# The first normalising of three groups moved from VectorE to GpSimd

## What was changed

`norm1` is defined on GpSimd too, with the same operands and the same waits, and works there for groups one to three; VectorE's does nothing for these, so it works only for group 0. In GpSimd's list of a period, `norm1` of a tile follows at once on its `var1`. The steps that stay in VectorE's list as `+norm1` issue nothing. All lists of GpSimd, ScalarE, TensorE and VectorE have new orders; some steps moved from the head of the period to the end of the first list and of the period.

```diff
         GPSIMD_PERIOD = """
-            var2.1 var2.2 var2.3 var2.4 quant1.0 quant1.1 quant1.2 diag.0 quant1.3 quant1.4 diag.1 +var1.0
-            +residual.0 diag.2 +var1.1 +residual.1 +var1.2 +var1.3 +var1.4 quant2.0 diag.3 quant2.2 quant2.4
-            +residual.2 +residual.3 +var2.0 +residual.4
+            quant1.2 quant1.3 quant1.4 +var1.0 +norm1.0 +var1.1 +norm1.1 +var1.2 +norm1.2 +residual.0 +var1.3
+            +norm1.3 diag.3 +var1.4 +norm1.4 quant2.0 quant2.2 quant2.4 +residual.1 +diag.0 +diag.1 +residual.2
+            +var2.0 +var2.1 +residual.3 +var2.2 +residual.4 +diag.2 +var2.3 +var2.4 +quant1.0 +quant1.1
         """
...
+            def norm1(g, t):
+                if g == 0:
+                    return
+                r = ROWS[t]
+                pool.wait_ge(S["rstd1"], upto("rstd1", g, t + 1))
+                if t >= 2:
+                    pool.wait_ge(S["xnt_filled"], upto("xnt_filled", g, t - 1))
+                elif g:
+                    pool.wait_ge(S["xnt_filled"], upto("xnt_filled", g - 1, TILES - 1 + t))
+                pool.tensor_scalar(xn1[0:r, t % 2, :], h0[0:r, g % 2, t, :], mv1[0:r, t, 0:1], small1[0:r, 0, t:t + 1],
+                                  ALU.subtract, ALU.mult).then_inc(S["xn1"], 1)
+
...
         VECTOR_PERIOD = """
-            hidden.2 conv.0 conv.1 conv_b.0 +embed.0 +stats1.0 +mean1.0 conv_b.1 +var1.0 conv.2 +embed.1 +norm1.0
-            +stats1.1 hidden.3 +mean1.1 hidden.4 conv_b.2 +var1.1 conv.3 +embed.2 +norm1.1 +stats1.2 conv_b.3
-            +mean1.2 conv.4 +var1.2 hidden.5 absmax.1 +norm1.2 hidden.6 +embed.3 absmax.2 +stats1.3 conv_b.4
-            conv.5 +mean1.3 conv_b.5 +embed.4 +var1.3 +stats1.4 +mean1.4 +var1.4 +norm1.3 hidden.7 +norm1.4
...
+            norm2.4 peak2.4 scale1.1 invert1.1 factor1.1 hidden.0 conv.0 +embed.0 +stats1.0 hidden.1 +mean1.0
+            conv_b.0 +var1.0 hidden.2 conv.1 +embed.1 +stats1.1 +mean1.1 hidden.3 +var1.1 conv_b.1 conv.2 hidden.4
+            +embed.2 conv_b.2 +stats1.2 absmax.1 +mean1.2 conv.3 +var1.2 absmax.2 conv_b.3 +embed.3 hidden.5
+            +stats1.3 hidden.6 +mean1.3 conv.4 +var1.3 conv.5 conv_b.4 +embed.4 +stats1.4 conv_b.5 +mean1.4
+            +var1.4 hidden.7 absmax.3 conv.6 conv_b.6 conv.7 conv_b.7 absmax.4 absmax.5 absmax.6 absmax.7 scale2.0
...
             def norm1(g, t):
+                if g:
+                    return
                 r = ROWS[t]
                 dve.wait_ge(S["rstd1"], upto("rstd1", g, t + 1))
                 if t >= 2:
```

More of the change, by code:

```diff
@@ L418, in build @@
         GPSIMD_FIRST = """
-            var1.0 var1.1 var1.2 var1.3 var1.4 residual.0 residual.1 var2.0 residual.2 residual.3 residual.4
+            var1.0 var1.1 var1.2 var1.3 var1.4 residual.0 residual.1 residual.2 residual.3 var2.0 residual.4
+            var2.1 diag.0 var2.2 var2.3 var2.4 diag.1 quant1.0 quant1.1 diag.2
         """
         GPSIMD_PERIOD = """
-            var2.1 var2.2 var2.3 var2.4 quant1.0 quant1.1 quant1.2 diag.0 quant1.3 quant1.4 diag.1 +var1.0
-            +residual.0 diag.2 +var1.1 +residual.1 +var1.2 +var1.3 +var1.4 quant2.0 diag.3 quant2.2 quant2.4
-            +residual.2 +residual.3 +var2.0 +residual.4
+            quant1.2 quant1.3 quant1.4 +var1.0 +norm1.0 +var1.1 +norm1.1 +var1.2 +norm1.2 +residual.0 +var1.3
+            +norm1.3 diag.3 +var1.4 +norm1.4 quant2.0 quant2.2 quant2.4 +residual.1 +diag.0 +diag.1 +residual.2
+            +var2.0 +var2.1 +residual.3 +var2.2 +residual.4 +diag.2 +var2.3 +var2.4 +quant1.0 +quant1.1
         """
         GPSIMD_LAST = """
-            var2.1 var2.2 diag.0 var2.3 var2.4 quant1.0 quant1.1 quant1.2 quant1.3 quant1.4 diag.1 diag.2 diag.3
-            quant2.0 quant2.2 quant2.4
+            quant1.2 quant1.3 quant1.4 diag.3 quant2.0 quant2.2 quant2.4
         """
@@ L501, in quant2 @@
                         .then_inc(S["q2_pool"], 1)
-            run(dict(diag=diagonals, var1=rstd1, quant1=quant1, quant2=quant2, residual=residual, var2=rstd2), GPSIMD_FIRST, GPSIMD_PERIOD, GPSIMD_LAST)
+            run(dict(norm1=norm1, diag=diagonals, var1=rstd1, quant1=quant1, quant2=quant2, residual=residual, var2=rstd2), GPSIMD_FIRST, GPSIMD_PERIOD, GPSIMD_LAST)
         SCALAR_FIRST = """
             pixels.0 pixels.1 unfold.1 pixels.2 pixels.3 pixels.4 pixels.5 unfold.3 pixels.6 pixels.7 pixels.8
[L508 to L512, removed]
+            pixels.9 pixels.10 pixels.11 turn1.0 turn1.1 keep_vals.0 keep_vals.1 turn1.2 qk.0 qk.1 qk.2
+            keep_vals.2 qk.3 turn1.3 turn1.4 keep_vals.3 keep_vals.4 exp.0 qk.4 qk.5 exp.1 turn_probs.0 exp.2 qk.6
+            turn_probs.1 qk.7 exp.3 raise_weights.0 raise_weights.1 turn_probs.2 turn_out.0 raise_weights.2
+            turn_probs.3 exp.4 exp.5 turn_out.1 raise_weights.3 turn_out.2 turn_weights.0 turn_probs.4
+            turn_probs.5 turn_out.3 exp.6 turn_out.4 turn_probs.6 turn_weights.1
         """
@@ L515, in build @@
             exp.7 turn_out.5 turn_probs.7 turn_out.6 turn_out.7 +pixels.0 +pixels.1 +pixels.2 +pixels.3 +pixels.4
[L516 to L522, removed]
+            +pixels.5 +pixels.6 +pixels.7 scaled1.0 scaled1.1 scaled1.2 +pixels.8 scaled1.3 scaled1.4 turn_quant.0
+            +pixels.9 turn_quant.1 turn_quant.2 +pixels.10 +pixels.11 rbc.0 hidden.0 hidden.1 silu.0 hidden.2
+            hidden.3 +turn1.0 silu.1 hidden.4 +turn1.1 silu.2 load_silu.0 +keep_vals.0 hidden.5 hidden.6 silu.3
+            silu.4 +turn1.2 silu.5 +keep_vals.1 +turn1.3 hidden.7 +keep_vals.2 +turn1.4 silu.6 +keep_vals.3 silu.7
+            +qk.0 +qk.1 +keep_vals.4 +qk.2 +qk.3 +qk.4 +qk.5 quant2.1 +qk.6 +qk.7 quant2.3 quant2.5 +exp.0
+            +turn_probs.0 +exp.1 +turn_probs.1 +exp.2 +turn_probs.2 +exp.3 +turn_out.0 +exp.4 +turn_probs.3
+            +turn_out.1 +turn_out.2 +exp.5 +turn_probs.4 +exp.6 +turn_probs.5 +turn_out.3 +turn_out.4
             +turn_probs.6
@@ L525, in build @@
         SCALAR_LAST = """
-            exp.7 turn_out.5 turn_probs.7 turn_out.6 load_silu.0 turn_out.7 scaled1.0 scaled1.1 scaled1.2
-            scaled1.3 scaled1.4 turn_quant.0 turn_quant.1 turn_quant.2 rbc.0 hidden.1 hidden.3 silu.0 silu.1
-            silu.2 hidden.5 silu.3 silu.4 hidden.7 silu.5 silu.6 silu.7 quant2.1 quant2.3 quant2.5
+            exp.7 turn_out.5 turn_probs.7 turn_out.6 turn_out.7 scaled1.0 scaled1.1 scaled1.2 scaled1.3 scaled1.4
+            turn_quant.0 turn_quant.1 turn_quant.2 rbc.0 hidden.1 load_silu.0 silu.0 hidden.3 silu.1 silu.2 silu.3
+            hidden.5 silu.4 hidden.7 silu.5 silu.6 silu.7 quant2.1 quant2.3 quant2.5
         """
@@ L695, in build @@
             pixels.0 pixels.1 table.0 table.1 table.2 pixels.2 wpt.0 pixels.3 wpt.1 pixels.4 wpt.2 pixels.5
[L696 to L703, removed]
+            patch.0 pixels.6 pixels.7 warm.1 pixels.8 patch.1 pixels.9 pixels.10 warm.2 pixels.11 patch.2 biases.0
+            turn1.0 turn1.1 vals.0 patch.3 turn1.2 vals.1 patch.4 turn1.3 vals.2 qk.0 qk.1 qk.2 qk.3 turn1.4
@@ new lines, in build @@
+            scores.0 vals.3 vals.4 scores.1 scores_b.1 qk.4 qk.5 scores.2 turn_probs.0 scores_b.2 qk.6 values.0
+            scores.3 turn_probs.1 scores_b.3 qk.7 turn_out.0 values.1 w_scale.0 scores.4 scores_b.4 turn_probs.2
+            out_bias.0 scores.5 scores_b.5 turn_probs.3 values.2 turn_out.1 scores.6 scores_b.6 turn_probs.4
+            turn_weights.0 turn_out.2 values.3 project.0 turn_weights.1 values.4 turn_probs.5 scores.7 turn_out.3
+            scores_b.7 values.5 turn_out.4 turn_probs.6 project.1 turn_weights.2 values.6 turn_out.5 turn_probs.7
@@ L704, in build @@
+            turn_weights.3 project.2 turn_out.6 values.7
         """
         TENSOR_PERIOD = """
[L706 to L714, removed]
@@ L715, in build @@
-            +turn_probs.3 +scores.6 +turn_out.2 +scores_b.6 +values.3 +turn_probs.4 +project.0 +values.4
-            +turn_probs.5 +scores.7 +turn_out.3 +scores_b.7 +values.5 +turn_out.4 +turn_probs.6 +project.1
-            +values.6 +turn_out.5 +turn_probs.7
+            project.3 turn_out.7 +pixels.0 project.4 +pixels.1 +pixels.2 +pixels.3 +pixels.4 +pixels.5 +pixels.6
+            +pixels.7 row_scale1.0 +pixels.8 row_scale1.1 +pixels.9 row_scale1.2 turn_quant.0 +pixels.10
+            row_scale1.3 turn_quant.1 +pixels.11 turn_quant.2 row_scale1.4 expand.0 +patch.0 expand.1 expand.2
@@ new lines, in build @@
+            +patch.1 expand.3 expand.4 +turn1.0 +patch.2 expand.5 +turn1.1 +vals.0 +patch.3 expand.6 +turn1.2
+            +vals.1 +patch.4 +turn1.3 expand.7 +vals.2 +turn1.4 +vals.3 +vals.4 +qk.0 +qk.1 +qk.2 turn_max.0 +qk.3
+            +qk.4 row_scale2.0 row_scale2.1 row_scale2.2 row_scale2.3 row_scale2.4 +qk.5 +qk.6 +qk.7 down.0 down.1
+            +scores.0 down.2 down.3 down.4 down.5 down.6 down.7 +scores.1 +scores_b.1 +turn_probs.0 +scores.2
+            +scores_b.2 +values.0 +scores.3 +turn_probs.1 +scores_b.3 +scores.4 +values.1 +turn_probs.2
@@ L718, in build @@
```

(51 more changed lines are left out.)

## The program it belongs to

```python
h = tokens(x) + position                     # 64 x 37 x 256
h = h + attention(layernorm(h))              # the first normalising
h = h + feed_forward(layernorm(h))
def layernorm(x):
    return (x - mean(x)) / sqrt(var(x) + 1e-5)
```

## Where the time went without the edit

| what | before |
|---|---|
| time, median of 3 runs | 351.89 us (350.82 to 359.2) |
| profiled execution, its time | 351.23 us |
| profiled execution, its span | 349.4 us |
| TensorE busy | 314.1 us (90%) |
| VectorE busy | 276.6 us (79%) |
| ScalarE busy | 221.8 us (63%) |
| GpSimd busy | 75.6 us (22%) |
| chain that ended last, by engine | PE 44%, DVE 33%, ACT 10%, POOL 2% |

### Profiler output for the unedited kernel

How to read it: one execution, slowest core, us unless ns; L and a number is a source line. 1 busy time by engine, 2 the same in 40 slices (tenths; PEclk the granted TensorE clock), 3 DMA queues, 4 the chain that set the end, 5 groups by cost and what they waited for, 6 DMA issues and landing times.

```text
span 349.4 us, 8418 instructions
## 1 busy us (share of the span) xinstructions
PE 314.1 (90%) x3350; PEld 238.7 (68%) x3354; DVE 276.6 (79%) x621; ACT 221.8 (63%) x405; POOL 75.6 (22%) x129
## 2 busy tenths in 40 slices
PE   6899999997998899998997899989988999989866
PEld 3677668885776568875775678867755778746535
DVE  4536447997899798786999799787998997867975
ACT  1542457657778784549778766569687946545932
POOL 1071100144131060032311320230410600360031
PEclk9999999999999999999999999999999999999989
DMA  8980049400000313900002316500003220000002
GB/s 166 250 275 0 3 126 163 78 2 2 1 1 19 107 35 98 179 5 0 2 0 72 77 59 134 97 3 2 0 1 102 57 73 2 2 4 0 0 2 69
DMA packets 46993, 19.78 MB, mean 57 GB/s; under 512 B 38338, under 2 KB 46186, under 8 KB 46954
## 3 DMA queue, kind: packets, MB, share of 16 engines
q1 hardware_dynamic: 46758, 19.07, 23.3%
q10 hardware_dynamic: 196, 0.17, 0.2%
HBM read 14.23 MB, written 5.00 MB: 55 GB/s over the span
## 4 chain that ended last, share of the span: by engine, by line
PE 44%; DVE 33%; ACT 10%; issue 6%; POOL 2%; DMA 2%; ACTq 0%; DVEq 0%; POOLq 0%
PE ps L732 11%; PE ps L894 7%; PE ps L837 6%; DVE region L1337 5%; PE ps L919 4%; DVE acc L1305 4%; DVE amax L1314 4%; DVE hs L1289 4%; PE ps L812 4%; DVE acc L1297 3%; PE ps L791 3%; DMA posz<-in_L_tok_b_proj_dram 2%; ACT patT L562 2%; POOL small L481 2%; ACT xn L631 2%
## 5 line engine op out<-in xcount | busy, mean ns | idle before, releaser
L791 PE MATMUL ps<-wpT,patT 128*128 128x256 f32 (+1 forms) x240 | 55.0, 381 | 1.0 <-DVE wpT L1122 0.6
L791 PEld LDWEIGHTS ps<-wpT,patT 128*128 128x128 f32 (+1 forms) x240 | 43.0, 182 | 9.1 <-DVE wpT L1122 0.7
L812 PE MATMUL ps<-xlnT,wqkv 128*128 128x296 f32 x128 | 36.3, 421 | 2.7 <-ACT kb L603 2.7
L616 ACT ACTIVATE pT<-ps 111x606 f32<-111x606 f32 x32 | 21.6, 676 | 26.5 <-PE ps L732 26.4
L1195 DVE TENSOR_REDUCE mxb<-ps 101x16 f32<-101x592 f32 x32 | 24.5, 765 | 12.1 <-PE ps L837 12.1
L1289 DVE TENSOR_TENSOR hs<-ps,rbc 128x592 f32<-128x592 f32 x32 | 24.0, 765 | 11.8 <-PE ps L957 10.9
L485 POOL TENSOR_TENSOR small<-small 128x1 f32<-128x1 f32 x20 | 11.3, 567 | 92.3 <-DVE small L1242 92.3
L812 PEld LDWEIGHTS ps<-xlnT,wqkv 128*128 128x128 f32 x128 | 22.7, 190 | 12.1 <-ACT kb L603 3.9
L837 PE MATMUL ps<-kb,qT 32*64 32x74 f32 (+1 forms) x1024 | 29.0, 233 | 2.1 <-ACT qT L598 0.5
L894 PE MATMUL ps<-vblk_room,pT 111*37 111x51 f32 (+3 forms) x768 | 27.9, 216 | 0.9 <-ACT pT L616 0.9
L654 ACT ACTIVATE acc<-hs,cb,cw 128x592 f32<-128x592 f32 x28 | 23.7, 886 | 7.8 <-DVE hs L1289 5.6
(11 more groups left out here) (128 smaller groups left out, 645.3 us busy)
## 6 DMA issues: line engine op xcount, KB each, us to landing
xr<-in_x_dram SPq DMA_DIRECT2D x18, 288.0 KB, 5.4
region<-in_L_ffn_w_dram SPq DMA_DIRECT2D x2, 1024.0 KB, 15.8
out_dram<-h SPq DMA_DIRECT2D x16, 128.0 KB, 1.8
vscr<-v SPq DMA_DIRECT2D x4, 408.0 KB, 2.6
vblk_room<-vscr SPq DMA_DIRECT2D x12, 127.5 KB
vblk_room<-in_x_dram SPq DMA_DIRECT2D x2, 540.0 KB, 6.9
vblk_room<-vscr SPq DMA_DIRECT2D x12, 76.5 KB
q<-in_L_tok_W_proj_dram SPq DMA_DIRECT2D x1, 768.0 KB, 10.0
```

Source lines behind the costliest of these rows:

```text
L791: ins = pe.matmul(ring_at(g, "patch", t)[0:r, 0:E], patT[:, c, t * P:t * P + r], wpT[:, c, :], start=(c == 0), stop=(c == PC - 1))
L812: ins = pe.matmul(ring_at(g, "qk", i)[:, 0:HALF], wqkv[:, k, m * P:(m + 1) * P], xlnT[:, k, n * HALF:(n + 1) * HALF], start=(k == 0), stop ...
```

## A guess before measuring

The prediction took VectorE to bound the first 40 us of each 75 us period and TensorE the other 35; -5.0 + 1.8 - 1.0 = -4.2 us, from 351.9 to about 347.7 us, range 343.5 to 352.

## Timing with the edit

The kernel now needs 2.9% more time.

The changed kernel takes 361.11 us (median of four runs, 359.73 to 363.19) against 351.4 us (four runs, 350.82 to 359.2): 1.0287 times as long, with a 95% interval of 1.0208 to 1.0366. It is slower. The ratios, and all times of the experiments, leave out executions that were over 1.5% longer at a lower clock than the fastest of the same kernel, so that of the move alone one execution of four is left, 363.34 us (the others took 370.1 to 371.5), and the profile of the orders alone is of an execution of 373.19 us, of which only stretches at clock 1.00 are read.

The account below looks back on a forecast made before the run.

Parts of the forecast that it names:

- VectorE is what limits the stretch, so what leaves it shortens it: In a period's first 40 us VectorE is busiest, 37.34 us; fifteen normalisings leaving it save 0.33 us each, 5.0 us.
- A pass takes about 0.40 us on GpSimd: GpSimd, busy 10.90 of those 40.00 us, does such a pass in about 0.40 us, so it has room.
- Working beside GpSimd costs VectorE 0.36 us in a third of the cases, 1.8 us in all: VectorE's scalar_tensor_tensor beside GpSimd's add took 1.19 us, not 0.83; expected for five of fifteen moves, 1.8 us lost.
- The longer way to the transposes is covered by other work: The moved normalising's longer way over GpSimd to the transposes should be hidden by other work; no cost counted.
- The new orders bring 1 us: What the new orders do besides counted as 1 us gained, estimated from TensorE's 2.25 us idle in its stretch.
- The way to slower: Each GpSimd pass takes 0.73 us and holds VectorE throughout: 6 us more, 358 us; over 2% slower had chance 0.04.

## Review

### Why the prediction was wrong

The forecast was 347.7 us, faster by 1%; the kernel takes 361.1 us, 2.9% more than before. The main cause is the GpSimd pass. Its subtract-and-multiply takes 1.31 to 1.78 us over 128 x 256 and 2.32 over the last tile's 80 x 256, where VectorE took 0.41; TensorE waits 2.74 us for the last tile of each group, and in two of three periods its clock then falls to 1.2 GHz. With the move alone, in the old orders, the kernel took 363.3 us; in a variant of the changed kernel, with another pair of operations in the pass and nothing else altered, it went from 363.6 to 354.7 us. The second cause, nearly as large in this kernel, is the new orders: with the normalising left on VectorE they took 358.7 us, and 3.3 us of the change's loss went away when two weight sums at the start were put back. Of the 12.0 us between the profiled executions 5.7 were lost in the three stretches with the moved passes and 6.3 elsewhere; 5.0 of these are the start, where the medians put the loss at 3.3.

Step by step:

- **VectorE is what limits the stretch, so what leaves it shortens it.** The first half was right: VectorE was busy 30.71 of 33.32 us in the stretch where the feed-forward's convolution overlaps the next group's embedding. The work did leave: 28.93 us stayed. The conclusion failed: the stretch grew to 35.49 us. The moved instruction is a link between VectorE's statistics and TensorE's turn of the tile, and TensorE needs the tile. The freed time was worth something only while the tile came in time: with constants in the pass and the clock at 1.00 the stretch took 33.3 us, with the same orders and the normalising on VectorE 34.3.
- **A pass takes about 0.40 us on GpSimd.** This is the step that failed first. The row behind it was multiply and add, with constants, from f32 into bf16. The pass that moved subtracts and multiplies by per-row scalars. It took 1.32 us where VectorE did not lengthen it; with constants in their place 1.17; with multiply and add on per-row scalars 0.67. So the per-row scalars cost about 0.15 us, and the pair of operations about 0.65; what is left of the 0.92 us is not explained.
- **Working beside GpSimd costs VectorE 0.36 us in a third of the cases, 1.8 us in all.** In the changed kernel this term came out at nothing; GpSimd paid instead. VectorE's two multiply-adds over 128 x 592 averaged 824 and 827 ns after, 824 and 864 before; GpSimd's last pass took 2.32 us in place of 1.32. It is not the tile of 80 rows: with the move alone, in the old orders, the same pass took 1.32 us. There VectorE did pay, 1.01 us for a multiply-add of 0.83, so who pays is not fixed. The Trainium skill's "GPSIMD Engine Reference", section "Specifications", says that GpSimd's interfaces to SBUF are shared with VectorE and that VectorE's instructions with two SBUF inputs contend for them. The changed kernel's trace agrees: the passes of 1.31 and 1.32 us had VectorE mostly idle or reading PSUM beside them, the one of 2.32 us four two-input instructions in a row. The same reference, section "Engine selection", has GpSimd roughly at line rate for one-input work; here its subtract-and-multiply took 3.2 times as long as VectorE's (1.32 and 0.41 us), and its multiply-and-add 1.6 times as long as VectorE's subtract-and-multiply (0.67 and 0.41), and the measurement decides.
- **The longer way to the transposes is covered by other work.** It was not: TensorE waited 14.2 us in all for the moved pass, against 5.6 us for VectorE's normalising before and 9.4 with the new orders and the normalising on VectorE. The forecast had no term for the clock: after a wait of 2.74 us eight matmuls took 3.28 us in one period, where they took 1.93 before. That price is not certain. Of the nine waits of 2.74 us in three variants (the change, with the weight sums back, with the row scale's copy back too) eight were followed by the lower clock; of the three of 1.82 us, with the pass on constants, one; of the three of 1.40 us, with multiply and add, none.
- **The new orders bring 1 us.** The sign was wrong. They did win 1.5 us at the end, from the last group's first scaling on, but lost 5.0 at the start in the profiled execution and about 1 us in each attention stretch. The edit itself hints at the start's loss: a sum that needs the weight's load was put ahead of the first embedding, and the load let it start only at 21.70 us, where the embedding had started at 19.81.
- **The way to slower** that was named was GpSimd holding VectorE up for 0.73 us a pass, 358 us. Its sign came true and its size came near, but by luck, as its mechanism did not: a pass took 1.3 us or more, and the engine held up was TensorE.

The 1.0 us of each attention stretch comes with the new orders, as it stays with the normalising on VectorE (42.65 us), but which move costs it is open: with the row scale's copy ahead of three pixel copies the stretch got 0.5 us shorter in two of three periods, while the one behind it began earlier and got longer. Why the stretch with the convolution is 1.0 us longer with the new orders alone was not isolated; there VectorE starts its first convolution after one scaled chunk rather than three and waits 0.95 us for ScalarE, which may be it. Nor is it shown why the two causes, 11.6 and 6.9 us alone, make only about 10 together.

### What to carry to other kernels

Price an instruction that moves to another engine by a row of that engine with the same pair of operations, not only the same size: here 0.40 us was read for what took 1.32, or 2.32 beside a busy VectorE. Freeing the busiest engine gains nothing if the instruction is a link between it and the next engine and comes out later there, so follow who waits for its output, and count the clock as a risk behind a wait of TensorE. In a fixed order, look at every step that moved ahead of a step that others wait for, and ask what data it needs: putting back two sums, the first of which had waited for a load, gained 3.3 us.

### What the runs showed of the hardware that was not expected

- On GpSimd the pair of operations sets the time of a two-operation pass over 128 x 256 in f32: subtract and multiply 1.31 to 1.32 us in the changed kernel (1.23 at the least, in the old orders), multiply and add 0.65 to 0.67 us, same tiles and per-row scalars, where VectorE does not lengthen the pass.
- Beside VectorE's run of instructions with two SBUF inputs either pass got about 1.0 us longer (1.32 to 2.32, 0.67 to 1.66), and VectorE's stayed at 0.76 to 0.85 us. In the old orders the last pass took 1.32 us beside two such instructions, and one of these 1.01 us.
- The same idle time of TensorE has no fixed price: after 2.74 us of it, the eight matmuls that follow took 1.93 us, their time at full clock, 3.28 and 2.93 us in the three periods of one execution, and 3.70 in another kernel. One wait of 1.82 us was followed by 3.47 us.
